# RWKV time mixing with a sorted mixture of experts: the output projection as twelve rounded products, with small work moved between VectorE and ScalarE

**Profiler page.** How to read it: one execution, slowest core, us unless ns; L and a number is a source line. 1 busy time by engine, 2 the same in 40 slices (tenths; PEclk the granted TensorE clock), 3 DMA queues, 4 the chain that set the end, 5 groups by cost and what they waited for, 6 DMA issues and landing times. The chain is left out here.

```text
span 607.0 us, 8730 instructions
## 1 busy us (share of the span) xinstructions
PE 566.5 (93%) x2404; PEld 408.5 (67%) x2404; DVE 530.1 (87%) x815; ACT 435.8 (72%) x838; POOL 281.4 (46%) x221
## 2 busy tenths in 40 slices
PE   4997689999999999999999999999989999999990
PEld 1444566677677768767776866885557888788880
DVE  6889989998998999899899989899999698767760
ACT  3637656686587667758767775956976998899982
POOL 2768515544452553445355344531051565666631
PEclk9999799999999999999999999999997999999996
DMA  9352550094048109205701920756854686878740
GB/s 343 143 70 77 205 67 0 1 244 103 1 174 139 37 12 250 84 0 184 143 19 38 254 56 1 221 146 257 255 160 135 191 251 205 264 228 220 238 151 0
DMA packets 40984, 84.46 MB, mean 139 GB/s; under 512 B 8751, under 2 KB 8751, under 8 KB 40818
## 3 DMA queue, kind: packets, MB, share of 16 engines
q1 hardware_dynamic: 30482, 56.67, 27.9%
q0 software_dynamic: 10464, 27.33, 20.6%
HBM read 66.95 MB, written 35.65 MB: 169 GB/s over the span
## 5 line engine op out<-in xcount | busy, mean ns | idle before, releaser
L1168 POOL TENSOR_TENSOR mixed<-unsplit,mixed 128x1024 fp32r<-128x1024 f32 x42 | 100.0, 2402 | 118.0 <-ACT mixed L775 118.0
L705 PE MATMUL y_ps<-w_e_hi,xgT 128*128 x312 | 108.6, 410 | 0.0
L539 PE MATMUL y_ps<-w_o,rw 128*128 128x512 f32 x224 | 100.8, 594 | 0.0
L526 PE MATMUL vb<-mixed,w_kvr 128*128 128x512 f32 x336 | 87.8, 411 | 6.9 <-DVE evn L1375 6.8
L526 PE MATMUL kb<-mixed,w_kvr 128*128 128x512 f32 x336 | 82.5, 394 | 5.7 <-POOL mixed L1168 3.1
L526 PE MATMUL rb<-mixed,w_kvr 128*128 128x512 f32 x336 | 86.8, 407 | 0.9 <-DVE ee L1389 0.9
L526 PEld LDWEIGHTS vb<-mixed,w_kvr 128*128 128x128 f32 x336 | 63.5, 193 | 24.9 <-DVE evn L1375 9.0
L526 PEld LDWEIGHTS kb<-mixed,w_kvr 128*128 128x128 f32 x336 | 62.1, 188 | 21.6 <-DVE state L1343 5.1
L526 PEld LDWEIGHTS rb<-mixed,w_kvr 128*128 128x128 f32 x336 | 62.5, 188 | 19.5 <-issue 5.7
L1184 POOL TENSOR_TENSOR ee<-ee,state 128x512 f32<-128x512 f32 x32 | 34.9, 1090 | 86.9 <-DVE state L1359 86.2
L1326 DVE SCALAR_TENSOR_TENSOR unsplit<-diff,vec,xb 128x512 f32<-128x512 f32 x96 | 68.2, 773 | 5.3 <-PE kb L526 5.0
(11 more groups left out here) (233 smaller groups left out, 1105.6 us busy)
## 6 DMA issues: line engine op xcount, KB each, us to landing
bias<-b_experts SPq DMA_DIRECT2D x39, 256.0 KB, 4.5
x_biased<-bo POOLq DMA_DIRECT2D x8, 1024.0 KB, 17.4
w_e_raw<-w_experts SPq DMA_DIRECT2D x8, 1024.0 KB, 8.0
rows<-x_biased SPq DMA_DIRECT2D x28, 256.0 KB, 3.6
x_rows<-rows SPq DMA_DIRECT2D x28, 256.0 KB, 7.2
xb<-xT SPq DMA_DIRECT2D x4, 1026.0 KB, 5.2
xb<-xT SPq DMA_DIRECT2D x3, 1024.0 KB, 4.9
w_raw<-w_square SPq DMA_DIRECT2D x2, 1024.0 KB, 10.6
```

The lines of the kernel that those rows point to most:

```text
L526: mm = pe.matmul(bank, w_kvr[m][:, a, h, o:o + P], mixed[m][:, bb, h, :], start=(k == 0), stop=(k == 3 * CH - 1))
L539: mm = pe.matmul(y_ps[:, j % 2, :], rw[:, half, c, j * P:(j + 1) * P], w_o[:, c, :], start=(c == 0), stop=(c == CH - 1))
L705: mm = pe.matmul(y_ps[:, n % 2, :], xgT[n % 3][:, a, c, :], w[:, bass.ds(p, 1), c, :].rearrange("p u o -> p (u o)"), start=(c == 0 and (a, ...
L1168: pool.tensor_tensor(mixed[m][:, LO, 2 * hp:2 * hp + 2, :], unsplit[m][:, LO, 2 * hp:2 * hp + 2, :], mixed[m][:, HI, 2 * hp:2 * hp + 2, :] ...
```

**Starting point.**

| what | value |
|---|---|
| time, median of 3 runs | 608.22 us |
| profiled execution: its own time, and its span | 608.76 us, 607.0 us |
| TensorE (PE) busy | 566.5 us (93%) |
| VectorE (DVE) busy | 530.1 us (87%) |
| ScalarE (ACT) busy | 435.8 us (72%) |
| GpSimd (POOL) busy | 281.4 us (46%) |
| `y_ps<-w_o,rw`: output projection, 224 records for 112 products | 100.8 us busy |
| `mixed<-unsplit` on ScalarE: rounding copy, 128x1024 | 1,055 ns each, x42 |
| `x1T<-t_ps`: ScalarE copies a turned row tile out of PSUM, 128x512 | 590 ns each |

**Computes.**

```python
k, v, r = xk @ Wk.T + bk, xv @ Wv.T + bv, xr @ Wr.T + br       # 512x512 each
wkv  = wkv_scan(k, v, time_decay, time_first)                   # num/den recurrence over time
x1   = layernorm(x + (sigmoid(r) * wkv) @ Wo.T + bo)            # Wo: the output projection
e    = argmax(x1 @ wg);  gate = softmax(x1 @ wg)[e]             # router, 8 experts
out  = layernorm(x1 + gate * (x1 @ W[e].T + b[e]))              # W: 8 x 512x512
```

**Modification.** The output projection takes three rounded products per chunk of channels, twelve per tile, where it took four `f32` ones. Its weight is rounded by ScalarE and its remainder taken by GpSimd once, in block 1; the result of each block is rounded by ScalarE (`result_hi`) and its remainder taken by VectorE (`result_lo`), both for 512 columns at a time. VectorE's cap of the gate and the addition of one inside `denominator` become one `min` and multiply; the addition of one goes to ScalarE. The averages and the shifts (mean times reciprocal deviation) of the row normalization go from VectorE to ScalarE. In ScalarE's step the first copy of a turned row tile stands ahead of the reciprocal guess of the block before. Buffers move; experts are kept in their own order, the last one or two are loaded and rounded in another place, and the scatter of a tile is issued one tile later.

```diff
+            def out_pair(bank, half, p, j):
+                name = parts_in[half, p]
+                for c in range(2 * p, 2 * p + 2):
+                    hi = rw_hi[name][c % 2][:, j * P:(j + 1) * P]
+                    lo = rw_lo[name][:, c % 2, j * P:(j + 1) * P]
+                    pe.matmul(bank, hi, w_o[:, c, :], start=(c == 0), stop=False)
+                    pe.matmul(bank, hi, w_o_lo[:, c, :], start=False, stop=False)
+                    mm = pe.matmul(bank, lo, w_o[:, c, :], start=False, stop=(c == CH - 1))
+                return mm
             def project_out(n, half, j):
-                pe.wait_ge(wkv_done, n * 2 + 2)
+                pe.wait_ge(wkv_done, n * CH + CH)
-                for c in range(CH):
-                    mm = pe.matmul(y_ps[:, j % 2, :], rw[:, half, c, j * P:(j + 1) * P], w_o[:, c, :],
-                                   start=(c == 0), stop=(c == CH - 1))
-                mm.then_inc(y_filled, 1)
+                out_pair(y_ps[:, j % 2, :], half, 0, j)
+                out_pair(y_ps[:, j % 2, :], half, 1, j).then_inc(y_filled, 1)
...
             def gate_r(i, c):        # ScalarE
-                act.activation(rb[:], rb[:], ACT.Exp, bias=nbr[:, c:c + 1], scale=-1.0).then_inc(er_ready, 1)
+                act.activation(rb[:], rb[:], ACT.Exp, bias=nbr[:, c:c + 1], scale=-1.0).then_inc(r_exp, 1)
+                act.wait_ge(r_exp, g + 1)
+                act.activation(rb[:], rb[:], ACT.Identity, bias=one_t[:], scale=1.0).then_inc(er_ready, 1)
+            def result_hi(i, half, p):
+                act.wait_ge(rw_raw, i * 2 + (p + 1))
+                for c in range(2):
+                    act.activation(rw_hi[parts_in[half, p]][c][:], er[guess_in[half, p]][:, c], ACT.Copy).then_inc(rw_rounded, 1)
             def deviation(n, h):
+                act.wait_ge(y_taken, n * TPB + (2 * h + 4))
+                act.activation(mean[:, two], row_sum[:, two], ACT.Copy, scale=-1.0 / H).then_inc(stats_done, 2)
...
+                act.activation(nmr[:, 2 * h:2 * h + 1], mean[:, 2 * h:2 * h + 1], ACT.Copy, scale=rstd[:, 2 * h:2 * h + 1])
...
             def step(s):             # ScalarE
-                if s.prev:
-                    reciprocal_guess(m, 1)
                 if s.prev2:
                     deviation(m2, 1)
...
                 if s.prev2:
                     move_turned(m2, 0)
+                if s.prev:
+                    reciprocal_guess(m, 1 - s.half, 1)
                 entry_weight(i, 1)
...
                     move_turned(m2, 1)
+                if s.prev:
+                    result_hi(m, 1 - s.half, 1)
...
-            def cap_gate(i, c):      # VectorE
-                dve.tensor_scalar(rb[:], rb[:], SIGMOID_CAP, None, ALU.min).then_inc(r_capped, 1)
             def denominator(i, c):
-                dve.scalar_tensor_tensor(out=ee[...], in0=rb[:], scalar=1.0, in1=ee[...], op0=ALU.add, op1=ALU.mult)
+                dve.scalar_tensor_tensor(out=ee[...], in0=rb[:], scalar=SIGMOID_CAP, in1=ee[...], op0=ALU.min, op1=ALU.mult)
+            def result_lo(i, half, p):
+                for c in range(2):
+                    dve.wait_ge(rw_rounded, i * CH + (2 * p + c + 1))
+                    dve.tensor_tensor(rw_lo[name][:, c], er[guess_in[half, p]][:, c], rw_hi[name][c][:].bitcast(F32),
+                                      ALU.subtract).then_inc(wkv_done, 1)
-            def shift(n, h):
-                dve.tensor_tensor(nmr[:, two], mean[:, two], rstd[:, two], ALU.mult).then_inc(nmr_ready, 1)
```

More of the change, by code:

```diff
@@ L73 @@
 HI, LO = range(2)
+END = HALVES
 SQ, SA, SB = range(3)
@@ L137, in build @@
         w_e_hi = place("w_e_hi", [P, EXPERTS, CH, H], F32R, at=base + 4 * mat)
-        rw_at = base + 6 * mat
-        rw = place("rw", [P, HALVES, CH, TB], F32, at=rw_at)
+        w_o_lo_at, odd_at = base + 7 * mat, base + 7 * mat + half_mat
+        pad_at = xb_at + 4 * CH * (TB + PAD)
+        w_o_raw = place("w_o_raw", [P, CH, H], F32, at=w_o_lo_at)
+        w_o_lo = place("w_o_lo", [P, CH, H], F32R, at=w_o_lo_at)
         cursor[0] = base + 8 * mat
         w_o_at = cursor[0]
-        w_o = place("w_o", [P, CH, H], F32)
+        w_o = place("w_o", [P, CH, H], F32R)
         diff_at = cursor[0]
@@ L147, in build @@
         evn = place("evn", [P, 2, 2, TB], F32)
-        er = place("er", [P, 2, 2, TB], F32)
+        pair = 4 * 2 * TB
+        even_at = cursor[0]
+        cursor[0] += 2 * pair
         e2 = place("e2", [P, 2, TB], F32)
@@ L159, in build @@
         wgs = place("wgs", [P, CH, EXPERTS], F32)
+        spare_at = cursor[0]
+        cursor[0] += 4 * TB
+        assert pad_at + 3 * 4 * TB <= xb_at + mat
+        part_places = {"even": (even_at, even_at + 4 * TB, even_at + pair), "odd": (odd_at, odd_at + 4 * TB, odd_at + pair),
+                       "late": (pad_at + pair, spare_at, pad_at)}
+        rw_hi, rw_lo, er = {}, {}, {}
+        for name, (hi0_at, hi1_at, lo_at) in part_places.items():
+            rw_hi[name] = [place(f"rw_hi_{name}{c}", [P, TB], F32R, at=at) for c, at in enumerate((hi0_at, hi1_at))]
+            rw_lo[name] = place(f"rw_lo_{name}", [P, 2, TB], F32R, at=lo_at)
+            er[name] = place(f"er_{name}", [P, 2, TB], F32, at=lo_at)
+        er["end"] = place("er_end", [P, 2, TB], F32, at=temps_at)
+        guess_in = {(0, 0): "even", (0, 1): "late", (1, 0): "odd", (1, 1): "late", (END, 0): "odd", (END, 1): "end"}
+        parts_in = {**guess_in, (END, 1): "even"}
         wdec = place("wdec", [P, CH], F32)
@@ L203, in build @@
         filled = place("filled", [P, P], F32, at=x1T_at)
[L205 to L210, removed]
+        w_raw = [place(f"w_raw{m}", [P, CH, H], F32, at=at) for m, at in enumerate((odd_at, rows_at, w_o_at))]
+        zero_row = place("zero_row", [1, ROW], F32, at=even_at)
+        ee_at, evn_at = temps_at, temps_at + 2 * pair
+        assert even_at == evn_at + 2 * pair
         e2_at = temps_at + 6 * pair
         state_at = e2_at + pair + 4 * TB
-        place_early = [place(f"place_early{n}", [P, PART, P], F32R, at=at) for n, at in enumerate((ee_at, evn_at, er_at))]
+        place_early = [place(f"place_early{n}", [P, PART, P], F32R, at=at) for n, at in enumerate((ee_at, ee_at + pair, evn_at))]
         xg = place("xg", [P, RING, ROW], F32, at=temps_at)
@@ L454, in _ @@
                 sp.dma_start(rows_last[:, j], sum_v[last * TPB + j]).then_inc(last_loaded, 16)
-            load_experts((6, 7))
+            sp.wait_ge(y_filled, last * TPB)
+            load_experts((7,))
             store_rows(last - 1, range(TPB))
@@ L639, in _, with out_first, out_second, out_last @@
                 project_out(before, 0, j)
-            def out_last(j):
-                bank = last_banks[j]
-                pe.wait_ge(wkv_done, last * 2 + 2)
+            def out_first(j):
+                pe.wait_ge(wkv_done, last * CH + 2)
                 if j == 0:
                     pe.wait_ge(den_ready, CHUNKS)
-                elif j == 1:
+                else:
                     pe.wait_ge(evn_ready, CHUNKS)
[L648 to L652, removed]
+                out_pair(last_banks[j], END, 0, j)
+            def out_second(j):
+                pe.wait_ge(wkv_done, CHUNKS)
+                out_pair(last_banks[j], END, 1, j).then_inc(y_filled, 1)
+            def out_last(j):
+                pe.wait_ge(wkv_done, CHUNKS)
+                pe.wait_ge(y_taken, last * TPB + (j - 1))
+                out_pair(last_banks[j], END, 0, j)
+                out_pair(last_banks[j], END, 1, j).then_inc(y_filled, 1)
             def turn_last(j):
@@ L711, in expert @@
                 return ahead
-            out_last(0)
+            out_first(0)
+            out_first(1)
+            out_second(0)
             turn_rows(before, 0)
-            out_last(1)
+            out_second(1)
             pe.wait_ge(a_scanned, CHUNKS)
@@ L730, in _ @@
             pe.wait_ge(tiles_ready, 1)
-            ahead = [place_of(expert_full, 0), place_of(slot_full, 0)]
+            ahead = [place_of(expert_full, 0)]
             for k in range(FULL):
@@ L736, in _ @@
                 pe.wait_ge(we_split, ahead[0] + 1)
-                ahead = expert(k, k % RING, ahead[1], ((expert_full, k + 1), (slot_full, k + 1)) if k + 1 < FULL else ())
+                ahead = expert(k, k % RING, ahead[0], ((expert_full, k + 1),) if k + 1 < FULL else ())
                 if k == 0:
@@ L756, in _ @@
             for r in range(rounds):
-                ahead = [place_of(slot_mixed, r * RING)]
+                ahead = [place_of(expert_mixed, r * RING)]
                 for m in range(RING):
@@ L760, in _ @@
                     turn(r * RING + (k + 2), r + (k + 2) // RING, (k + 2) % RING)
-                    ahead = expert(r * RING + k, k % RING, ahead[0], ((slot_mixed, r * RING + (m + 1)),) if m + 1 < RING else ())
-            ahead = [place_of(slot_mixed, rounds * RING)]
```

(110 more changed lines are left out.)

95 lines of the change are left out of this document (38 added, 57 removed).

**Outcome.** The kernel now needs 2.6% more time.

| | before | after |
|---|---|---|
| time, median of 8 runs each | 608.4 us | 624.34 us |
| ratio of the times, with its 95% interval | | 1.0264 (1.0242 to 1.0286) |
| profiled execution: its own time, and its span | 608.76, 607.0 us | 622.9, 621.2 us |
| a steady block (distance of VectorE's first difference, five blocks) | 52.26 us | 53.41 us |

The change made the kernel 2.6% slower, where 595 us was forecast. First the engines' lines of the page after, and its row of the granted clock, in 40 slices of the span.

What follows compares the result with a forecast made beforehand. TensorE was taken to set the pace in the steady blocks, VectorE close behind. From 608.2 us, six steady blocks gain 14, the last block loses 2 and the first gives back 1: 595 us, range 588 to 603.

Steps and rivals of the forecast that it cites:

- TensorE's saving per tile: Output projection on TensorE: a tile falls from 3.45 to 2.72 us, 2.9 us less for the four tiles of a block.
- VectorE's and ScalarE's work: Work per steady block: VectorE 2.5 us less, about 47.2 us; ScalarE about 6 us more, near 43 of 49 us.
- I allow 0.6 us of new waits per block: Steady blocks: VectorE's Newton step waits for ScalarE's reciprocal guess, now behind a turned tile's copy; 0.6 us per block.
- TensorE sets the pace, and VectorE stands close behind: Steady blocks before the change: TensorE busy 50.00 of 50 us sets the pace, VectorE with 47.69 us close behind.
- The order of guess and router copy: ScalarE's step: a turned tile is copied ahead of the reciprocal guess VectorE waits for; 0.6 us of new waits per block.
- The two ends: First block, without remainders, gives back about 1 us; around the last, eight remainders (4.9 us) against four caps (2.8) lose 2.
- The strongest way to the other side: ScalarE's fixed order makes VectorE wait 3 us or more per block; block stays 52 us, about 611 us; slower: chance 0.07.

**Why the prediction was wrong.**

The forecast was 595 us with a range of 588 to 603; the kernel took 624.34 us. It held in what it said of the work of single engines and failed in the waits between them.

**TensorE's saving per tile: right.** Twelve rounded products were put at 2.72 us instead of 3.45. After the change an output tile runs from 278.38 to 281.15 us, 2.77 us. TensorE was to need 49.2 us per block; with the twelve products in, VectorE's caps of the gate left out and nothing moved to ScalarE it was busy 49.1 us.

**VectorE's and ScalarE's work: right in the sum.** 47.2 us of VectorE's work per block was forecast and 47.5 measured; for ScalarE 43 and 42.5. A remainder was put at 0.61 us and took 0.685, so the four cost 2.7 us; the caps and averages that went made up for most of it.

**"I allow 0.6 us of new waits per block": wrong, and the step that failed.** The forecast was a block of 49.8 us. VectorE's gaps grew by 3.5 us per block (2.4 to 6.0 us), more than the 2.4 us of work it lost, and the block came to 53.4 us. What ended nearly all the new gaps was ScalarE. **The main cause of the measured outcome is the one operation on ScalarE that adds one to the gate before VectorE may use it.** With that operation of 0.66 us left out and the rest of the change kept, the kernel took 609.1 us instead of 624.3, 15.3 us less, and was level with the kernel before. ScalarE was not full (42.5 of 53.4 us). It was late: it works in fixed order and waits for VectorE itself, and VectorE then stood still for the gate 16 times out of 32, for 22.8 us in all. Not every operation counted in full: four of them are 2.6 us per block, and leaving them out made the block 1.4 us shorter.

**What kept the rest of the gain away.** The kernel without that addition was still 16.4 us above one that had the twelve products, no caps of the gate, and nothing moved to ScalarE (592.7 us). VectorE's work was nearly the same in the two (47.4 and 47.8 us per block), and its gaps were 4.6 and 2.1 us. In the first it waited from 100 to 360 us 8.8 us for the reciprocal guess and 6.9 us for the V projection. How this divides between the rounding copies, the averages and shifts on ScalarE and the order of guess and router copy was not taken apart, and the remainders were only in the first of the two.

**"TensorE sets the pace, and VectorE stands close behind": wrong for the kernel before, but not the source of this miss.** A busy share of 100% for TensorE was read as the bound, and VectorE's 95% as slack of 2.4 us. That slack is short waits, and 2.1 to 2.4 us of them stayed in all three kernels that had neither the moved work nor the remainders. With the twelve products alone, and nothing added to the steady blocks, the block stayed at 52.2 us (52.3 before), and the kernel took 611.6 us: TensorE's saving turned into gaps. With VectorE's four caps left out as well, the block fell to 49.9 us, the length that was forecast, and the kernel to 592.7. The change took as much work off both engines as that kernel did (TensorE's twelve products, VectorE at 47.5 us), so this reading did not lengthen its block; the waits did.

**The order of guess and router copy: a wait seen beforehand, and not the main cause.** The copy ahead of the guess gave VectorE a wait of about 1.6 us in each block, where 0.6 us was allowed. With the guess put back first, this wait was gone and the kernel took 622.4 us: other waits took up three quarters of it.

**The two ends: both terms wrong.** The first block was to give back 1 us. Instead 5.8 us were lost up to the difference of block 2, of which 3.9 us are two remainders of VectorE beside GpSimd's remainder of the output weight (5.23 us instead of 1.3), a term the sum did not have. Behind the steady blocks 2 us were to be lost; up to the first expert product it was 4.0 us. There one wait of VectorE for the gate took 5.06 us, behind an R projection that TensorE ran in 4.42 us instead of 2.84.

**The strongest way to the other side** was put as waits of 3 us or more per block for ScalarE and 611 us, with a chance of 0.07. It named the mechanism, and 3.5 us of new gaps is its size. Its time was too low because it left the block at 52 us, where the same waits gave 53.4, and because it charged the ends with only a few us.

**The half clock of TensorE stood nowhere in the sum, and its share is small in the steady blocks.** A slow stretch (1.2 GHz) behind a gap made a V projection take 4.26 us instead of 2.72, yet from 100 to 360 us VectorE waited only 1.1 us for the K projections behind such stretches, where its waits for that projection had been 4.2 us before the change. It can cost more: with the output weight's rounding and remainder placed earlier in block 1, the same waits came to 6.1 us, and the gain of 3.3 us in block 1 was gone (624.0 us in all). The half clock was not tried by itself.

**What a full undoing shows.** With all the moved work back on VectorE and only the twelve products and the parts of the result left, the kernel took 623.9 us: the four remainders put VectorE at 52.3 us of work and the block at 53.5 us. So either the remainders cost VectorE's time or their room is bought with ScalarE's lateness, and both came to the same length.

**What to carry to other kernels.**

Where one engine is busy 100% of a loop and another 95%, treat both as the bound: take the second one's short waits as part of its time, and count a saving on the first only as far as the second has also been relieved. Work moved off a full engine is free only if the engine that takes it does not stand in the same chain; follow who releases whom around the new operation. Here 32 operations of 0.66 us (21 us of work on an engine that was busy 80% of the time) cost 15 us. The cheapest look ahead is the change without its costs. Here the products without the parts gained nothing, and with VectorE's caps left out as well they gained 16 us: that shows what there is to buy, and that it has to be bought without new waits.

**What the runs showed of the hardware.**

VectorE's operations with two SBUF inputs were held up by GpSimd's subtraction: a pair of 1.3 us took 5.23 us beside a pair of 5.20 us on GpSimd, and a multiply of 1.22 us took 3.31. GpSimd was held up too, as its pair took 6.37 us beside that multiply. The kernel before had no such place in its steady blocks, as its multiply of 128x1024 took 1,218 to 1,226 ns all 16 times.

TensorE's clock fell behind gaps of 1.6 to 2.5 us in a kernel that kept it 94% busy in the steady blocks; before, it stayed at 1.00 there. A kernel whose TensorE is relieved can so be given a slower one. The length of the gap did not decide it: a gap of 2.68 us was not followed by a slow stretch in the changed kernel, and was followed by one in the kernel with the weight rounded earlier. With the guess put back first, of two gaps of 1.20 and 1.21 us the first was followed by a V projection of 4.41 us from start to start, and the second was not:

```profile
298.20:302.00 3.80, 3.80 (x12) 2.98 (x12) 3.77 (x5) 2.29 (x6) 2.33 (x2) 0.56 1.04 162
351.70:354.70 3.00, 3.00 (x14) 2.15 (x13) 2.97 (x4) 1.66 (x5) 2.39 (x2) 1.00 1.08 191
```

The products alone, with gaps of up to 1.2 us from 150 to 350 us, kept 1.00 there.
